# Three GNN layers on one core: the split of the next layer's weights moves from GpSimd to ScalarE and VectorE

## The chip, the cores and the metric

The kernel runs on one core of a Trainium2 chip. The metric is the device time of one execution in microseconds, the median of several runs. Below, TensorE is PE (its weight loads PEld), VectorE is DVE, ScalarE is ACT, GpSimd is POOL, and SyncE (SP) issues most DMAs.

## The reference, cut to what matters

There are B = 64 graphs of 128 nodes with 256 features. Three layers of the same form are applied, each with its own parameters, and then the input is added and the sum normalised once more:

```python
for l in range(3):
    si = x @ attn_w[l, :256]; sj = x @ attn_w[l, 256:]
    scores = si[:, :, None] + sj[:, None, :] + attn_b[l]
    scores = where(scores >= 0, scores, 0.2 * scores)  # mask: adj + identity > 0
    attn = softmax(where(mask, scores, -inf))
    h = layernorm(x + attn @ x, g1[l], beta1[l])
    ff = gelu(h @ W1[l] + b1[l]) @ W2[l] + b2[l]     # W1 256x1024, W2 1024x256
    x = layernorm(h + ff, g2[l], beta2[l])
return layernorm_plain(x_input + x)
```

## The kernel before, in words

The tensor X holds all graphs in SBUF. Four graphs make a group (512 tokens), so there are NG = 16 groups a layer and U = 48 units, unit u being group u % 16 of layer u // 16. All products run in a split form: a float32 operand is written as a high part, rounded to the matmul's format (`float32r`), and a low part, the difference, and a product is hi*hi + hi*lo + lo*hi. So whoever makes an operand makes two tiles, one by rounding (a copy) and one by subtraction.

The work is a software pipeline written out by hand (`run_steps`, L238): every engine runs the same sequence of steps, each with its own list of calls, and semaphores tie them together. Each engine works strictly in its order. In step t:

- TensorE runs the MLP of unit t: `first_product(t, c)` for c = 0 to 7 (L965), each six matmuls into one of three PSUM tiles `ps_hid`, then `second_product(t, b)` for the four graphs (L983). Between them stand `mix_neighbours(t+1)` (L942, twelve matmuls, behind block 1), `spread_scores(t+2)`, `transpose_z(t+1)` and `transpose_probs(t+2)` (L934). `first_product(t, 0)` waits for `w1_split` and `ht_hi`, and after its four ht_hi matmuls for `ht_lo` (L978). `first_product(t, c)` waits for `act_low(t, c-3)`, since that frees its PSUM tile. `second_product(t, 0)` waits for `w2_split`.
- ScalarE runs `gelu(t, c)` (L575: the Gelu in PSUM, then the rounding to act_hi) eight times, then `x_high(t+2)`, `normalise1(t+1)`, `softmax_numerators(t+2)` (L526), `h_high(t+1)`, `pt_high(t+2)`, `normalise2(t-1)`, and loads the Gelu table again (L587).
- VectorE has `add_mlp(t-1)`, then `act_low(t, 0..7)` (L766) with `statistics2(t-1)`, `add_mix(t+1, 0)`, `add_mix(t+1, 1)` (L724), `compare(t+2)`, `statistics1(t+1)` and the aggregates between them, then `masked_scores(t+2)`, `x_low(t+2)` (L711), `leaky_minimum(t+2)` (L697: a leaky ReLU and a reduction to neg_max), `invert_sums(t+2)`, `token_dots(t+3)` (L652: eight dot products by row), `h_low(t+1)` (L759, makes ht_lo) and `pt_low(t+2)`.
- GpSimd has `scale_residual(t)` (L444), `offsets(t+2)`, `scales1(t+1)`, `scales2(t-1)` (L418), `shift_residual(t)` (L452), `scale_x(t-1)` and `shift_x(t-1)` (L265, L270). The last two update X; the four whole-group passes are multiplications or additions of 128x1024.
- SyncE loads the adjacency matrices, and in step l*16 + 15 the next layer's weights (`load_weights`, L296), each load behind the semaphore of the split before it.

The weights lie in one set of tiles (`w1_raw`, `w1_hi`, `w1_lo`, and the same for w2). The layer's edge lies between step 15 (group 15 of layer 0) and step 16, and again between 31 and 32. There GpSimd makes the new tiles. `split_w1` (L389) stands in step 15 behind `scales2`, as the old W1 is free after the eighth block; `split_w2` (L395) is the first call of step 16, as the old W2 is free after the last second_product. Each is two instructions of 128x2048. `shift_x` of group 14 is put off to step 16. In layer 2 there is no next layer, but an output stage that adds the input and normalises (`out=True`).

The functions that the change touches are `split_w1`, `split_w2` and `step` of GpSimd, `step` of ScalarE and `step` of VectorE.

Of the kernel before, what the change touches and what calls it, by code (L numbers as in the profile page):

```python
# [5 lines left out]
ALU = mybir.AluOpType  # L6
ACT = mybir.ActivationFunctionType
F32 = mybir.dt.float32
# [10 lines left out]
def gnn_layers_resnorm_kernel(nc, x, adj, attn_w, attn_b, W1, b1, W2, b2, g1, beta1, g2, beta2, y_dram):  # L19
# [27 lines left out]
    with ExitStack() as ctx:  # L47
# [326 lines left out]
        def _(pool):  # L374
# [11 lines left out]
                pool.wait_ge(hi_done, n + 1)  # L386
                pool.tensor_tensor(lo, raw, hi.bitcast(F32), ALU.subtract).then_inc(lo_done, 1)

            def split_w1(l):  # L389
                pool.wait_ge(w1_in, 16 * l + 16)  # L390

                hold(pool, hid_mm, l * (NG * KF))
                split(w1_raw[:, :, :], w1_hi[:, :, :], w1_lo[:, :, :], l, w1_hi_done, w1_split)

            def split_w2(l):  # L395
                pool.wait_ge(w2_in, 16 * l + 16)

                hold(pool, mlp_mm, l * (NG * 2))
                split(w2_raw[:, :, :], w2_hi[:, :, :], w2_lo[:, :, :], l, w2_hi_done, w2_split)

            def scales(n, first, moments_done, moments, scratch, norm_step, scratch_used):

# [56 lines left out]
            def start():  # L459
                for tile in (ident, neg_ident):  # L460
                    pool.memset(tile[:, :], 0.0).then_inc(ident_done, 1)
                pool.memset(minus_half[:, :], -0.5).then_inc(norm_const, 1)

                for i, free in enumerate((z2_done, x_step)):
                    pool.memset(res2[:, i:i + 1], 0.0).then_inc(free, 1)
                pool.memset(scratch2[:, 0, 0:1], 0.0).then_inc(norm2_step, 1)
                pool.wait_ge(ident_done, 2)
                for tile, fill in ((ident, 1.0), (neg_ident, -1.0)):
                    pool.affine_select(out=tile[:, :], in_=tile[:, :], compare_op=ALU.not_equal, fill=fill, base=0,
                                       pattern=[[-1, P]], channel_multiplier=1).then_inc(ident_done, 1)  # L470
                pool.wait_ge(norm_const, 1)
                offsets(0)
                split_w1(0)
                offsets(1)
                scales1(0)
                pool.wait_ge(rows_in, 16 * N_ROWS)
                pool.tensor_tensor(c1_rows[:, :, :], c1_rows[:, :, :], b2_rows[:, :, :], ALU.add).then_inc(c1_done, 1)
                split_w2(0)

            def step(t, dots=True, scores=True, mix=True, mlp=True, close=True, out=False, write=False,  # L480
                     next_w1=None, next_w2=None, update=True, before_last=False):
                if next_w2 is not None:
                    split_w2(next_w2)
                if mlp:
                    scale_residual(t)
                if scores:
                    offsets(t + 2)
                if mix:
                    scales1(t + 1)
                if next_w2 is not None:  # L490

                    shift_x(pool, t - 2)
                if close:
                    scales2(t - 1)
                if next_w1 is not None:
                    split_w1(next_w1)
                if mlp:
                    shift_residual(t)
                if out:
                    normalise3(t - 2)  # L500
                if before_last:
                    shift_last_input()
                if close and update and not before_last:
                    scale_x(pool, t - 1)
                    if next_w1 is None:
                        shift_x(pool, t - 1)

            def finish():

# [9 lines left out]
        def _(act):  # L519
# [55 lines left out]
            def gelu(u, c):  # L575
# [6 lines left out]
                act.wait_ge(gelu_done, KF * u + c + 1)  # L582
                act.activation(act_hi[:, c, :], ps_hid[c % 3][:, :], ACT.Copy).then_inc(act_hi_done, 1)  # L583

            def load_table(func):

                act.activation(table_junk[:, 0:1], ident[:, 0:1], func)  # L587
# [33 lines left out]
            def step(t, dots=True, scores=True, mix=True, mlp=True, close=True, out=False, write=False,  # L621
                     next_w1=None, next_w2=None, update=True, before_last=False):
                if mlp:
                    for c in range(KF):
                        gelu(t, c)
                if scores:
                    x_high(t + 2)
                if mix:
                    normalise1(t + 1)
                if scores:  # L630
                    softmax_numerators(t + 2)
                if mix:
                    h_high(t + 1)
                if scores:
                    pt_high(t + 2)
                if close and update:
                    normalise2(t - 1)
                if mix:
                    load_table(ACT.Gelu)
# [12 lines left out]
        def _(dve):  # L652
# [113 lines left out]
            def act_low(u, c):  # L766
                dve.wait_ge(act_hi_done, KF * u + c + 1)
                if c == 0:
# [2 lines left out]
                dve.tensor_tensor(act_lo[:, c, :], ps_hid[c % 3][:, :], act_hi[:, c, :].bitcast(F32), ALU.subtract  # L771
                                  ).then_inc(act_lo_done, 1)

            def add_mlp(u):

                dve.wait_ge(q_step, 2 * u + 2)
# [71 lines left out]
            def step(t, dots=True, scores=True, mix=True, mlp=True, close=True, out=False, write=False,  # L848
# [11 lines left out]
                if mix:  # L860
                    add_mix(t + 1, 0)
                low(2)
                if mix:
                    add_mix(t + 1, 1)
                low(3)
# [20 lines left out]
                    x_low(t + 2)  # L886
                if scores:
                    leaky_minimum(t + 2)
                if out:
                    statistics3(t - 2)  # L890
                    if scores:
# [175 lines left out]
```

## Time and profile before

| | |
|---|---|
| time, median of 3 runs | 1326.3 us (1326.06 to 1326.61) |
| profiled execution | span 1323.2 us from the first to the last instruction; the page has no other time of it |
| PE busy | 1246.7 us, 94% |
| ACT busy | 1067.6 us, 81% |
| DVE busy | 1042.6 us, 79% |
| POOL busy | 836.9 us, 63% |
| DMA | 47.22 MB, mean 36 GB/s |
| mean granted TensorE clock | 0.983 |

All times in the trace are microseconds from the start of the span. Idle time of an engine is told by what ended it: `[11.99 <-DVE ht_lo L763]` is an idle time of 11.99 us that the instruction of line 763 on DVE ended. A line of the timeline merges neighbouring instructions of one kind, with their count behind the x. The names of tiles leave their numbers out: w_raw, w_hi and w_lo stand for the tiles of W1 and of W2, ps_hid for any of the three, res for res1 or res2.

### The profile page before, as it was taken

Reading aid. Unit: us, or ns where it says so; the run is one execution under the profiler, and the core shown is the slowest. Engines: PE = TensorE matmul, PEld = TensorE weight load, DVE = VectorE, ACT = ScalarE, POOL = GpSimd, SP = SyncE. Lnnn points to the kernel's source line nnn. Section 1 sums busy time; section 2 is a strip of 40 time slices with the busy share of each in tenths; the row PEclk is TensorE's granted clock in tenths of the full one; section 3 lists DMA queues with packets and bytes.
Section 4 is the critical chain, followed back from the end, with each engine's and each line's share of the span. In section 5 each row is a group of like instructions: output and inputs, shape, how many; then the busy total and the mean of one; then the engine's idle time right before and its main releaser. Section 6 shows DMA issues by size and latency. Waiting matters only on the chain.

```text
span 1323.2 us, 28854 instructions
## 1 busy us (share of the span) xinstructions
PE 1246.7 (94%) x8256; PEld 1138.1 (86%) x8256; DVE 1042.6 (79%) x2794; ACT 1067.6 (81%) x1917; POOL 836.9 (63%) x916
## 2 busy tenths in 40 slices
PE   1899999999999789999999999969999999999993
PEld 1798999999899679999899999958899999989983
DVE  6777777777777887877777777787789889889856
ACT  1878888888888668888888888857888888888871
POOL 4445656656565846556565655675577777777776
PEclk9999999999999989999999999989999999999997
DMA  8600000000002000000000000200111111112111
GB/s 235 199 9 16 8 8 8 16 8 8 16 8 71 9 9 8 16 8 8 16 8 8 8 16 8 71 8 8 33 56 40 40 63 55 40 50 69 43 54 64
DMA packets 60899, 47.22 MB, mean 36 GB/s; under 512 B 6464, under 2 KB 59456, under 8 KB 60864
## 3 DMA queue, kind: packets, MB, share of 16 engines
q1 hardware_dynamic: 54112, 42.74, 10.3%
q10 hardware_dynamic: 6752, 4.08, 1.1%
q8 instruction: 14, 0.23, 0.1%
q14 instruction: 21, 0.17, 0.0%
HBM read 38.42 MB, written 8.39 MB: 35 GB/s over the span
## 4 chain that ended last, share of the span: by engine, by line
PE 91%; issue 3%; DVE 2%; ACT 1%; ACTq 1%; POOL 1%; DMA 0%; DVEq 0%; POOLq 0%; SPq 0%
PE ps_hid L976 27%; PE ps_hid L980 14%; PE ps_mlp L999 13%; PE ps_mlp L995 13%; PE ps_mlp L994 13%; PE ps_mix L920 5%; PE ps_mix L961 3%; PE ps_scores L939 1%; PE ps_scores L930 1%; ACTq L594 1%; DVE dot_junk L667 1%; ACT z L547 0%; POOL w_raw L429 0%; POOL scratch L411 0%; DVE x_lo L715 0%
## 5 line engine op out<-in xcount | busy, mean ns | idle before, releaser
L994 PE MATMUL ps_mlp<-w_hi,act_hi 128*128 128x256 f32 x1536 | 384.3, 289 | 0.0
L580 ACT ACTIVATE ps_hid<-ps_hid,b_cols 128x512 f32<-128x512 f32 x384 | 254.2, 662 | 148.3 <-PE ps_hid L980 122.7
L995 PE MATMUL ps_mlp<-w_lo,act_hi 128*128 128x256 f32 x1536 | 372.6, 281 | 0.0
L771 DVE TENSOR_TENSOR act_lo<-ps_hid,act_hi 128x512 fp32r<-128x512 f32 x384 | 258.5, 684 | 144.6 <-ACT act_hi L583 139.5
L995 PEld LDWEIGHTS ps_mlp<-w_lo,act_hi 128*128 128x128 f32 x1536 | 289.7, 189 | 0.1
L994 PEld LDWEIGHTS ps_mlp<-w_hi,act_hi 128*128 128x128 f32 x1536 | 289.2, 188 | 0.1
L980 PE MATMUL ps_hid<-ht_lo,w_hi 128*128 128x512 f32 x768 | 242.4, 397 | 24.0 <-DVE ht_lo L763 24.0
L976 PE MATMUL ps_hid<-ht_hi,w_hi 128*128 128x512 f32 x768 | 241.9, 396 | 3.0 <-ACT ht_hi L573 1.9
L976 PE MATMUL ps_hid<-ht_hi,w_lo 128*128 128x512 f32 x768 | 242.1, 396 | 0.0
L583 ACT ACTIVATE act_hi<-ps_hid 128x512 fp32r<-128x512 f32 x384 | 230.0, 599 | 12.1
L268 POOL TENSOR_TENSOR X<-X,g_rows (+2 forms) x46 | 110.6, 2405 | 176.5 <-ACT X L547 176.4
L999 PE MATMUL ps_mlp<-w_hi,act_lo 128*128 128x256 f32 x1536 | 213.8, 282 | 0.0
L980 PEld LDWEIGHTS ps_hid<-ht_lo,w_hi 128*128 128x128 f32 x768 | 145.3, 190 | 60.1 <-DVE ht_lo L763 26.2
L999 PEld LDWEIGHTS ps_mlp<-w_hi,act_lo 128*128 128x128 f32 x1536 | 195.6, 188 | 0.0
L976 PEld LDWEIGHTS ps_hid<-ht_hi,w_lo 128*128 128x128 f32 x768 | 145.3, 189 | 34.0
L380 POOL TENSOR_SCALAR offset<-offset,neg_si 128x128 f32<-128x128 f32 x192 | 71.6, 373 | 157.0 <-DVE offset L685 143.4
L976 PEld LDWEIGHTS ps_hid<-ht_hi,w_hi 128*128 128x128 f32 x768 | 138.7, 189 | 28.9 <-issue 2.2
L411 POOL TENSOR_TENSOR scratch<-scratch,minus_half 128x4 f32<-128x4 f32 x112 | 151.9, 1356 | 9.3
L742 DVE BATCH_NORM_STATS2 stats<-res 128x6 f32<-128x256 f32 x384 | 134.0, 412 | 0.0
L449 POOL TENSOR_TENSOR q<-z,g_rows 128x1024 f32<-128x1024 f32 x48 | 115.5, 2405 | 19.9 <-DVE res L781 19.9
L456 POOL TENSOR_TENSOR q<-q,c_rows 128x1024 f32<-128x1024 f32 x48 | 116.1, 2419 | 1.8
L273 POOL TENSOR_TENSOR X<-X,beta_rows (+2 forms) x46 | 110.4, 2399 | 10.0 <-POOL X L268 9.5
(69 smaller groups left out, 2030.0 us busy)
## 6 DMA issues: line engine op xcount, KB each, us to landing
adj_in<-in_adj_dram SPq DMA_DIRECT2D x47, 256.0 KB, 2.8
w_raw<-in_x_dram SPq DMA_DIRECT2D x15, 512.0 KB, 3.5
out_dram<-w_raw SPq DMA_DIRECT2D x15, 512.0 KB, 3.3
X<-in_x_dram SPq DMA_DIRECT2D x1, 6144.0 KB, 24.1
w_raw<-in_L_gnn_W_dram SPq DMA_DIRECT2D x4, 1024.0 KB, 6.1
w_raw<-in_L_gnn_W_dram ACTq DMA_DIRECT2D x2, 1024.0 KB, 9.9
X<-in_x_dram SPq DMA_DIRECT2D x3, 512.0 KB, 4.6
X<-in_x_dram SPq DMA_DIRECT2D x1, 1024.0 KB, 14.6
```

The lines of the kernel that those rows point to most:

```text
L411: pool.tensor_tensor(rstd, var, minus_half[:, :], ALU.pow).then_inc(norm_step, 1)
L449: pool.tensor_tensor(by_graph(q[:, :]), by_graph(z1[:, :]), rows4(g1_rows, u), ALU.mult).then_inc(q_step, 1)
L456: pool.tensor_tensor(by_graph(q[:, :]), by_graph(q[:, :]), rows4(c1_rows, u), ALU.add).then_inc(q_step, 1)
L580: act.activation(ps_hid[c % 3][:, :], ps_hid[c % 3][:, :], ACT.Gelu, bias=col(b1_cols, u, c)).then_inc(gelu_done, 1)
L583: act.activation(act_hi[:, c, :], ps_hid[c % 3][:, :], ACT.Copy).then_inc(act_hi_done, 1)
L742: dve.bn_stats(stats[:, b, :], src(b)).then_inc(stats_done, 1)
L771: dve.tensor_tensor(act_lo[:, c, :], ps_hid[c % 3][:, :], act_hi[:, c, :].bitcast(F32), ALU.subtract).then_inc(act_lo_done, 1)
L976: pe.matmul(dst, w[:, k, cols], ht_hi[:, k, :], start=(n + k == 0), stop=False)
L980: last = pe.matmul(dst, w1_hi[:, k, cols], ht_lo[:, k, :], start=False, stop=(k == KD - 1))
L994: pe.matmul(dst, act_hi[:, c, tok], w2_hi[:, c, :], start=(c == 0), stop=False)
L995: pe.matmul(dst, act_hi[:, c, tok], w2_lo[:, c, :], start=False, stop=False)
L999: last = pe.matmul(dst, act_lo[:, c, tok], w2_hi[:, c, :], start=False, stop=(c == KF - 1))
```

## The change

GpSimd keeps the split of layer 0's weights, in the start. At the two later edges ScalarE makes the high parts with one ACTIVATE (Copy) each and VectorE the low parts with one subtraction each. `w1_high` stands in step 15 on ScalarE behind the eighth Gelu, `w1_low` on VectorE behind `leaky_minimum`. `w2_high` stands in step 16 behind the second Gelu, `w2_low` behind `act_low(2)` and ahead of `add_mix(t+1, 1)`. `shift_x` of group 14 goes back to step 15.

```diff
--- before.py
+++ after.py
@@ -386,17 +386,13 @@
                 pool.wait_ge(hi_done, n + 1)
                 pool.tensor_tensor(lo, raw, hi.bitcast(F32), ALU.subtract).then_inc(lo_done, 1)
 
-            def split_w1(l):
-                pool.wait_ge(w1_in, 16 * l + 16)
-
-                hold(pool, hid_mm, l * (NG * KF))
-                split(w1_raw[:, :, :], w1_hi[:, :, :], w1_lo[:, :, :], l, w1_hi_done, w1_split)
-
-            def split_w2(l):
-                pool.wait_ge(w2_in, 16 * l + 16)
-
-                hold(pool, mlp_mm, l * (NG * 2))
-                split(w2_raw[:, :, :], w2_hi[:, :, :], w2_lo[:, :, :], l, w2_hi_done, w2_split)
+            def split_w1():
+                pool.wait_ge(w1_in, 16)
+                split(w1_raw[:, :, :], w1_hi[:, :, :], w1_lo[:, :, :], 0, w1_hi_done, w1_split)
+
+            def split_w2():
+                pool.wait_ge(w2_in, 16)
+                split(w2_raw[:, :, :], w2_hi[:, :, :], w2_lo[:, :, :], 0, w2_hi_done, w2_split)
 
             def scales(n, first, moments_done, moments, scratch, norm_step, scratch_used):
 
@@ -470,30 +466,23 @@
                                        pattern=[[-1, P]], channel_multiplier=1).then_inc(ident_done, 1)
                 pool.wait_ge(norm_const, 1)
                 offsets(0)
-                split_w1(0)
+                split_w1()
                 offsets(1)
                 scales1(0)
                 pool.wait_ge(rows_in, 16 * N_ROWS)
                 pool.tensor_tensor(c1_rows[:, :, :], c1_rows[:, :, :], b2_rows[:, :, :], ALU.add).then_inc(c1_done, 1)
-                split_w2(0)
+                split_w2()
 
             def step(t, dots=True, scores=True, mix=True, mlp=True, close=True, out=False, write=False,
                      next_w1=None, next_w2=None, update=True, before_last=False):
-                if next_w2 is not None:
-                    split_w2(next_w2)
                 if mlp:
                     scale_residual(t)
                 if scores:
                     offsets(t + 2)
                 if mix:
                     scales1(t + 1)
-                if next_w2 is not None:
-
-                    shift_x(pool, t - 2)
                 if close:
                     scales2(t - 1)
-                if next_w1 is not None:
-                    split_w1(next_w1)
                 if mlp:
                     shift_residual(t)
                 if out:
@@ -502,8 +491,7 @@
                     shift_last_input()
                 if close and update and not before_last:
                     scale_x(pool, t - 1)
-                    if next_w1 is None:
-                        shift_x(pool, t - 1)
+                    shift_x(pool, t - 1)
 
             def finish():
 
@@ -581,6 +569,18 @@
                                ).then_inc(gelu_done, 1)
                 act.wait_ge(gelu_done, KF * u + c + 1)
                 act.activation(act_hi[:, c, :], ps_hid[c % 3][:, :], ACT.Copy).then_inc(act_hi_done, 1)
+
+            def w1_high(l):
+                act.wait_ge(w1_in, 16 * l + 16)
+
+                hold(act, hid_mm, l * (NG * KF))
+                act.activation(w1_hi[:, :, :], w1_raw[:, :, :], ACT.Copy).then_inc(w1_hi_done, 1)
+
+            def w2_high(l):
+                act.wait_ge(w2_in, 16 * l + 16)
+
+                hold(act, mlp_mm, l * (NG * 2))
+                act.activation(w2_hi[:, :, :], w2_raw[:, :, :], ACT.Copy).then_inc(w2_hi_done, 1)
 
             def load_table(func):
 
@@ -623,6 +623,10 @@
                 if mlp:
                     for c in range(KF):
                         gelu(t, c)
+                        if next_w2 is not None and c == 1:
+                            w2_high(next_w2)
+                if next_w1 is not None:
+                    w1_high(next_w1)
                 if scores:
                     x_high(t + 2)
                 if mix:
@@ -770,6 +774,16 @@
                     need(dve, mlp_mm, 2 * u)
                 dve.tensor_tensor(act_lo[:, c, :], ps_hid[c % 3][:, :], act_hi[:, c, :].bitcast(F32), ALU.subtract
                                   ).then_inc(act_lo_done, 1)
+
+            def w1_low(l):
+                hold(dve, w1_hi_done, l + 1)
+                dve.tensor_tensor(w1_lo[:, :, :], w1_raw[:, :, :], w1_hi[:, :, :].bitcast(F32), ALU.subtract
+                                  ).then_inc(w1_split, 1)
+
+            def w2_low(l):
+                hold(dve, w2_hi_done, l + 1)
+                dve.tensor_tensor(w2_lo[:, :, :], w2_raw[:, :, :], w2_hi[:, :, :].bitcast(F32), ALU.subtract
+                                  ).then_inc(w2_split, 1)
 
             def add_mlp(u):
 
@@ -860,6 +874,8 @@
                 if mix:
                     add_mix(t + 1, 0)
                 low(2)
+                if next_w2 is not None:
+                    w2_low(next_w2)
                 if mix:
                     add_mix(t + 1, 1)
                 low(3)
@@ -886,6 +902,8 @@
                     x_low(t + 2)
                 if scores:
                     leaky_minimum(t + 2)
+                if next_w1 is not None:
+                    w1_low(next_w1)
                 if out:
                     statistics3(t - 2)
                     if scores:
```

## Rows read from the trace of the kernel before

**Rows 1.** The page: busy time of each engine, share of the span, instructions.

```profile
PE 1246.7 (94%) x8256; PEld 1138.1 (86%) x8256; DVE 1042.6 (79%) x2794; ACT 1067.6 (81%) x1917; POOL 836.9 (63%) x916
```

**Rows 2.** The chain that ended last: start, us, engine, tile, line.

```profile
430.88 1.43 PE ps_mix L920 x12
...
446.32 1.66 ACT prob L533 x8
...
470.51 2.34 PE ps_mix L920 x12
...
497.51 1.43 PE ps_mix L920 x12
```

**Rows 3.** TensorE's timeline: start, us, operation [idle before it <- releaser].

```profile
427.93 0.62 PE L976 MATMUL ps_hid<-ht_hi,w_hi 128*128 128x512 f32 x2
...
437.71 0.62 PE L976 MATMUL ps_hid<-ht_hi,w_hi 128*128 128x512 f32 x2
...
450.36 0.60 PE L939 MATMUL ps_scores<-ident,prob 128*128 128x128 f32 x4
...
453.64 0.63 PE L976 MATMUL ps_hid<-ht_hi,w_hi 128*128 128x512 f32 x2
...
466.73 1.22 PE L980 MATMUL ps_hid<-ht_lo,w_hi 128*128 128x512 f32 x2 [11.99 <-DVE ht_lo L763]
```

**Rows 4.** VectorE's timeline, at the first edge, and two steps later.

```profile
443.33 1.22 DVE L715 TENSOR_TENSOR x_lo<-X,x_hi 128x1024 fp32r<-128x1024 f32 x1
...
444.47 0.68 DVE L700 SCALAR_TENSOR_TENSOR neg_scores<-neg_scores 128x512 f32<-128x512 f32 x1
...
448.38 4.31 DVE L667 SCALAR_TENSOR_TENSOR dot_junk<-X,wi_rows 128x256 f32<-128x256 f32 x1 [0.20 <-issue]
...
459.65 4.70 DVE L667 SCALAR_TENSOR_TENSOR dot_junk<-X,wj_rows 128x256 f32<-128x256 f32 x1
...
515.18 0.43 DVE L667 SCALAR_TENSOR_TENSOR dot_junk<-X,wi_rows 128x256 f32 x1 [0.37 <-issue]
...
518.09 1.22 DVE L763 TENSOR_TENSOR ht_lo<-ps_mix,ht_hi 128x1024 fp32r<-128x1024 f32 x1
```

**Rows 5.** GpSimd's timeline at the first edge.

```profile
441.36 1.04 POOL L411 TENSOR_TENSOR scratch<-scratch,minus_half 128x4 f32<-128x4 f32 x1
...
443.49 1.96 POOL L411 TENSOR_TENSOR scratch<-scratch,minus_half 128x4 f32<-128x4 f32 x1
...
447.81 4.59 POOL L387 TENSOR_TENSOR w_lo<-w_raw,w_hi 128x2048 fp32r<-128x2048 f32 x1
```

**Rows 6.** ScalarE's timeline at the first edge.

```profile
441.99 1.05 ACT L524 ACTIVATE x_hi<-X 128x1024 fp32r<-128x1024 f32 x1
...
451.00 0.60 ACT L542 ACTIVATE pt_hi<-ps_scores 128x512 fp32r<-128x512 f32 x1 [0.64 <-PE ps_scores L939]
...
451.49 2.07 ACT L547 ACTIVATE X<-res,scratch 128x256 f32<-128x256 f32 x4
...
454.87 0.20 ACT L587 ACTIVATE table_junk<-ident 128x1 f32<-128x1 f32 x1
```

**Rows 7.** Window 458 to 462: busy time by engine, granted clock, DMA share, GB/s.

```profile
458.00:462.00 4.00, 0.00 (x0) 0.00 (x0) 4.00 (x3) 0.00 (x0) 3.92 (x2) 0.60 0.00 0
```

**Rows 8.** Groups of instructions by form: busy us, mean ns, idle before.

```profile
L771 DVE TENSOR_TENSOR act_lo<-ps_hid,act_hi 128x512 fp32r<-128x512 f32 x384 | 258.5, 684 | 144.6 <-ACT act_hi L583 139.5
...
L580 ACT ACTIVATE ps_hid<-ps_hid,b_cols 128x512 f32<-128x512 f32 x384 | 254.2, 662 | 148.3 <-PE ps_hid L980 122.7
...
L732 DVE SCALAR_TENSOR_TENSOR res<-ps_mix,row_inv,X 128x256 f32<-128x256 f32 x192 | 83.1, 474 | 0.0
```

**Rows 9.** Timeline of all engines in step 1, two lines of it.

```profile
56.53 2.41 POOL L456 TENSOR_TENSOR q<-q,c_rows 128x1024 f32<-128x1024 f32 x1
...
57.41 2.60 DVE L715 TENSOR_TENSOR x_lo<-X,x_hi 128x1024 fp32r<-128x1024 f32 x1
```

**Rows 10.** SyncE's timeline in step 15: the loads of the next weights.

```profile
416.08 0.42 SPq L302 DMA_DIRECT2D w_raw<-in_L_gnn_W_dram  x1
```

## The prediction

> **What bounds the kernel now.** The busy shares come first: TensorE (PE) is busy 94% of the span [rows 1], and VectorE and ScalarE are well below it, so outside the head and tail only a hole in TensorE's work is worth looking for. The chain of waits, read in time, shows where the holes are. The twelve mixing matmuls start once per step. A step takes 453.64 - 427.93 = 25.71 us [rows 3], but from the start of one mixing at the edge to the next are 470.51 - 430.88 = 39.63 us, and the following takes 497.51 - 470.51 = 27.00 us [rows 2]. So one layer's edge costs 13.9 + 1.3 = **15.2 us**. The second edge repeats it 426.7 us later to within 0.02 us: 30.4 us in all, the most that this change can give back.
>
> TensorE's timeline names the wait: after the four matmuls that need only ht_hi, it stands 11.99 us for ht_lo [rows 3]. VectorE's timeline shows why ht_lo is late. The first dot product takes 4.31 us [rows 4] where an undisturbed one takes 0.43 [rows 4], and it ends just as GpSimd's 4.59 us subtraction of the weights ends [rows 5]. Four more dots behave alike, one behind each further GpSimd pass (the shift, the scale, the second rounding, the second subtraction): VectorE gets in one dot between two passes. I call it the convoy. It keeps five dots some 14 us too long. While TensorE stands, its granted clock falls from 1.00 (2.4 GHz) to a mean of 0.60 in the stretch 458 to 462 [rows 7], on its way to the lower level of 0.50 (1.2 GHz), and the matmuls behind the wait take 1.22 us for two where 0.63 is usual [rows 3]; the twelve mixing matmuls take 2.34 instead of 1.43 us [rows 2]. The clock explains 13.9 + 1.3 - 12.0 = 3.2 us but for the 0.4 us of other small delays: 2.8 us.
>
> **The change, part by part.** Off GpSimd, at each edge, go two roundings and two subtractions, and the shift of group 14 returns to its usual place. With them goes the convoy's cause; this gives back 15.2 us if nothing else takes its place. Onto ScalarE go two copies of 128x2048, onto VectorE two subtractions of 128x2048; the first pair is in step 15, the second in step 16. (Times below are those of the trace before, first edge.) The layer-0 splits and all DMAs stay. The wait for the weights costs nothing: SP issued the load at 416.08 [rows 10], 26 us before the first use. The next load waits for w1_split and w2_split, which are signalled hundreds of us ahead of it.
>
> *Sizes.* A 128x512 copy takes 0.60 us and a 128x1024 one 1.05 [rows 6]; by that slope 128x2048 takes 1.9 us and delays ScalarE by 1.8 (doubling 1.05 gives the upper bound 2.1, the slope of the streams alone 1.7). VectorE's subtraction takes 0.684 us for 512 [rows 8] and 1.22 for 1024 [rows 4]: 2.3 us for 2048 by slope, 2.4 by doubling. As no such wide form is on VectorE here, I keep GpSimd's 4.59 as the far end, for the rivals.
>
> *Step 15, ScalarE and GpSimd.* w1_high takes the place where x_high started, 441.99 [rows 6], so x_high ends at 444.85 instead of 443.04. x_low was already running at 443.33 [rows 4] and held GpSimd's power instruction, which took 1.96 us at 443.49 instead of its usual 1.04 [rows 5]. With x_low gone from there, GpSimd ends scales2 0.9 us sooner and starts shift_residual's 2.4 us pass at about 444.87; x_low comes at 444.95 and waits. The trace has this very meeting in step 1: the pass at 56.53 for 2.41 us, x_low at 57.41 for 2.60 in place of 1.22 [rows 4, 9]. So x_low ends near 448.4, the leaky minimum and the reduction at 449.7, and w1_low runs 449.6 to 451.9.
>
> *Step 15, the path.* The exponentials start at 449.75 instead of 446.32 [rows 2] and end near 451.35. TensorE's transposes of them stood at 450.36 [rows 3]: **1.0 us** lost. From the exponentials' start to normalise2 lie 451.49 - 446.32 = 5.17 us, less 0.64 that was a wait for TensorE [rows 2, 6]: normalise2 now at 454.2, the Gelu table ready 3.58 us later (451.49 to 454.87 + 0.20 [rows 6]), at 457.8. VectorE: the reciprocal at 451.9, the dots 0.4 later and 518.09 - 515.18 = 2.91 us long [rows 4], h_low to 456.4. TensorE wants ht_lo 0.93 us into the step, at 453.64 + 1.0 + 0.93 = 455.6: another **0.9 us**, 1.9 so far.
>
> *Step 16.* From 457.8, two Gelus of 0.66 [rows 8] and two copies of 0.60 put w2_high at 460.25, Gelu 2 behind it at 462.05, act_low(2) at 463.5 and w2_low at 464.1 to 466.35. Behind it on VectorE stand add_mix(17, 1), two additions of 0.47 [rows 8], and act_low(3), which ends at 467.7. Who waits for that is the seventh of the eight hidden blocks, which TensorE would start at 437.71 + 25.71 = 463.42 [rows 3] and now starts at 467.8: **4.4 us** behind in all, 2.5 of them in this step. From there it is level: act_low(4) is done before the eighth block wants it, the aggregates come 0.2 us later than usual against the block while normalise1 has over 1 us to spare, and step 17 loses its 1.3 us.
>
> *Sum.* 15.2 - 4.4 = 10.8 us at each edge, 21.6 in all. The profiled execution's span is 1323.2 us and the median of the runs 1326.3; I carry the 3.1 us between them unchanged. Span 1301.6, time **1304.7 us**.
>
> *The lock against the rows.* Rows 9 show a GpSimd pass holding x_low. The leaky minimum, however, ran its normal 0.68 us at 444.47 inside the power instruction's 1.96 us [rows 4, 5]. The Trainium skill (SBUF — State Buffer, Who interferes with whom) says that whoever issues first has the shared pair "for the whole instruction". By the page the leaky minimum is held whichever of x_low and the pass comes first, and the loss stays at 4.4 to 4.6 us; by the row it can slip past, if x_low is first, and the loss is 3.1 us. They meet within 0.1 us, so that order is not sure.
>
> **The rivals.**
> *No meeting.* x_low starts ahead of the pass and the leaky minimum slips in. Then the exponentials wait only for w1_high, 1.8 us late: Gelu 0 at 456.3, the seventh block at 466.5, 3.1 us lost, 1302.1 us. For it: the margin of 0.1 us and the row at 444.47. Against: step 1. Chance 0.17.
> *Small losses.* The subtraction and copy are shorter than I take them, or VectorE catches up: 2.2 us lost or less, 1300.3 us. Chance 0.06.
> *The clock falls.* TensorE stands about 2 us ahead of the seventh block. Its clock in the trace fell some 4 us into the 12 us stand [rows 7], which speaks against; there is no 2 us stand in mid-layer to look at, so it stays possible. At the price of before, 2.8 us an edge: 1310.3 us. Chance 0.14.
> *w2_low meets the scale pass of step 16.* GpSimd waits for normalise2's end (456.3), then makes three passes of 2.4 us, of the form in rows 9: the last, scale_residual(16), ends at 464.1, the moment w2_low starts. If the passes slip by a few tenths behind VectorE, w2_low is held up to 2.3 us: 1309.3 us. Chance 0.11.
> *Slower: the convoy comes back.* GpSimd's next passes start at 456.7, 1.5 us after the dots end. If w1_low takes over 3.8 us (GpSimd's took 4.59 [rows 5]), three dots fall under the scale and the shift and h_low ends near 463.0, 6.6 us later; w2_low adds 2.3 more, and a clock that falls as before but over more busy matmuls costs about 5. 4.4 + 6.6 + 2.3 + 5.0 = 18.3 us an edge, 3.1 more than before: 1332.5 us. Against: the slope of the two rows, 1.05 ns a column. Chance 0.04.
> *No change.* The convoy isn't the cause, ht_lo is late for another reason: 1326 us. Against: each long dot ends with a GpSimd pass. Chance 0.03. Somewhere between 1313 and 1323 us, from several of these at once: 0.05.
>
> **How the numbers follow.** The forecast has 0.40 and gives the time, 1304.7. The range goes from the small losses, 1300.3, to the clock case with a copy at its upper bound, 1311.5; it leaves out half of the small losses, the mixed cases, no change and slower, somewhat under 2 in 10. A measurement of this kernel tells apart about 0.2%, 2.7 us. Faster 0.93, same 0.03, slower 0.04.
>
> **What would show it right or wrong.** On VectorE at the edge: no dot above 0.5 us, x_lo near 3.5 us in step 15, w_lo at 2.3 us. On ScalarE: two copies of 1.9 us. On TensorE: in place of 11.99 us, waits of about 1.0 (exponentials), 0.9 (ht_lo) and 2.1 to 2.5 us (act_lo, seventh block), granted clock 1.00 throughout, mixing starts 27.6 and 28.2 us apart in place of 39.63 and 27.00. I am wrong if a dot is still held, if the clock falls, or if the loss per edge is outside 2.2 to 8.

## The result and the profile after

The changed kernel takes 1306.4 us (median of 4 runs, 1305.84 to 1307.04) against 1326.45 us for the kernel before on the same chip: a ratio of 0.9853, interval 0.9841 to 0.9865, 20.1 us less. The forecast was 1304.7 us, the range 1300.3 to 1311.5.

The page of the changed kernel, its head and its busy shares (compare [rows 1]):

```profile
span 1304.1 us, 28858 instructions
...
PE 1245.5 (96%) x8256; PEld 1136.4 (87%) x8256; DVE 1022.9 (78%) x2798; ACT 1073.4 (82%) x1921; POOL 808.9 (62%) x908
```

TensorE does the same work, the span is 19.1 us shorter. Its timeline shows where (start, us, operation, idle time before it and what ended that); the first mixing matmul of a step stands for the step.

```profile
432.28 0.28 PE L938 MATMUL ps_mix<-x_hi,pt_hi 128*128 128x256 f32 x1
...
453.05 0.65 PE L957 MATMUL ps_scores<-ident,prob 128*128 128x128 f32 x4 [0.68 <-ACT prob L521]
...
459.56 0.28 PE L938 MATMUL ps_mix<-x_hi,pt_hi 128*128 128x256 f32 x1
...
469.02 1.22 PE L994 MATMUL ps_hid<-ht_hi,w_hi 128*128 128x512 f32 x2 [2.00 <-DVE act_lo L775]
...
489.39 0.28 PE L938 MATMUL ps_mix<-x_hi,pt_hi 128*128 128x256 f32 x1
...
849.46 0.28 PE L938 MATMUL ps_mix<-x_hi,pt_hi 128*128 128x256 f32 x1
...
876.72 0.28 PE L938 MATMUL ps_mix<-x_hi,pt_hi 128*128 128x256 f32 x1
...
886.19 0.73 PE L994 MATMUL ps_hid<-ht_hi,w_hi 128*128 128x512 f32 x2 [2.00 <-DVE act_lo L775]
...
905.01 0.28 PE L938 MATMUL ps_mix<-x_hi,pt_hi 128*128 128x256 f32 x1
```

The 11.99 us wait for ht_lo [rows 3] is gone. The first mixing matmuls now start 27.28 and 29.83 us apart at the first edge and 27.26 and 28.29 at the second, with a usual step at 25.72. So the edges lose 5.67 and 4.11 us where each lost 15.2 [rows 2], 20.6 us less in all. The difference of the spans is 1.5 us smaller because this execution began later: step 1's first mixing matmul starts at 72.20 us, in the one of before at 70.64. The issue of b1's DMAs on ScalarE is longer there (10.32 us instead of 8.34), which may be the reason; that isn't shown. It is no effect of the change: in the changed kernel's second profile (after_again) the matmul stands at 70.53.

Two long waits are left in each edge, 0.68 us for the exponentials and 2.00 us for act_low. VectorE's timeline shows what makes them (its last two lines come later in step 16):

```profile
446.54 3.37 DVE L719 TENSOR_TENSOR x_lo<-X,x_hi 128x1024 fp32r<-128x1024 f32 x1 [1.55 <-ACT x_hi L512]
...
451.15 2.28 DVE L780 TENSOR_TENSOR w_lo<-w_raw,w_hi 128x2048 fp32r<-128x2048 f32 x1
...
455.83 0.42 DVE L671 SCALAR_TENSOR_TENSOR dot_junk<-X,wj_rows 128x256 f32<-128x256 f32 x1
...
456.31 1.21 DVE L767 TENSOR_TENSOR ht_lo<-ps_mix,ht_hi 128x1024 fp32r<-128x1024 f32 x1
...
465.21 2.37 DVE L785 TENSOR_TENSOR w_lo<-w_raw,w_hi 128x2048 fp32r<-128x2048 f32 x1
...
468.30 0.67 DVE L775 TENSOR_TENSOR act_lo<-ps_hid,act_hi 128x512 fp32r<-128x512 f32 x1
...
476.27 1.22 DVE L719 TENSOR_TENSOR x_lo<-X,x_hi 128x1024 fp32r<-128x1024 f32 x1
477.40 2.89 DVE L704 SCALAR_TENSOR_TENSOR neg_scores<-neg_scores 128x512 f32<-128x512 f32 x1
```

Here x_lo takes 3.37 us instead of 1.22 [rows 4], no dot is above 0.42 us, the two low parts of the weights take 2.28 and 2.37 us, and act_low(3) at 468.30 comes behind the second. GpSimd's and ScalarE's timelines at the same place:

```profile
445.06 1.04 POOL L407 TENSOR_TENSOR scratch<-scratch,minus_half 128x4 f32<-128x4 f32 x1
...
446.44 2.39 POOL L452 TENSOR_TENSOR q<-q,c_rows 128x1024 f32<-128x1024 f32 x1
...
463.03 2.41 POOL L445 TENSOR_TENSOR q<-z,g_rows 128x1024 f32<-128x1024 f32 x1
...
476.29 3.45 POOL L452 TENSOR_TENSOR q<-q,c_rows 128x1024 f32<-128x1024 f32 x1
```

```profile
443.56 1.91 ACT L577 ACTIVATE w_hi<-w_raw 128x2048 fp32r<-128x2048 f32 x1
...
451.27 0.40 ACT L521 ACTIVATE prob<-neg_scores,neg_max 128x128 f32<-128x128 f32 x1 [1.59 <-DVE neg_max L707]
...
461.48 1.91 ACT L583 ACTIVATE w_hi<-w_raw 128x2048 fp32r<-128x2048 f32 x1
```

The power instruction is back at 1.04 us (it took 1.96 [rows 5]), and the pass of shift_residual starts at 446.44, 0.10 us ahead of x_lo: the meeting of step 1 [rows 9], as forecast.

A second meeting wasn't forecast, and it answers a question that the prediction left open. At 476.27 the next x_lo starts 0.02 us ahead of shift_residual's next pass. It takes its usual 1.22 us and the pass is held (3.45 us instead of 2.39). But once x_lo has ended, the pass runs and the leaky minimum (line 704), VectorE's next instruction, is held in turn: 2.89 us instead of 0.68, to 480.29, 0.55 us behind the end of the pass. The profile lists no wait of TensorE there.

One row speaks against the forecast. The two matmuls at 469.02 take 1.22 us, the two at 886.19 only 0.73. The windows of the first edge (busy time by engine, then granted clock, DMA share, GB/s):

```profile
468.00:470.00 2.00, 0.98 (x2) 0.84 (x3) 2.00 (x4) 0.45 (x1) 0.19 (x1) 0.75 0.00 0
470.00:472.00 2.00, 2.00 (x6) 1.59 (x5) 2.00 (x14) 0.00 (x0) 1.30 (x4) 0.50 0.45 129
472.00:474.00 2.00, 2.00 (x12) 1.64 (x11) 1.18 (x3) 1.52 (x3) 1.51 (x3) 0.90 0.04 11
```

The granted clock falls to its lower level (0.50 is 1.2 GHz) for 3.4 us, in the first edge only. That costs 5.67 - 4.11 = 1.6 us.

### The profile page after: what moved, and what is told of

Its sections match the earlier page's. It is cut to its first block and busy times, and to the rows that moved or that the text cites. A ratio compares the mean times of both kernels' runs of the same rounds, so it can differ in the third digit from the quotient of the medians.

```text
span 1304.1 us, 28858 instructions
## 1 busy us (share of the span) xinstructions
PE 1245.5 (96%) x8256; PEld 1136.4 (87%) x8256; DVE 1022.9 (78%) x2798; ACT 1073.4 (82%) x1921; POOL 808.9 (62%) x908
```

## The experiments

In what follows the loss of a step is the time between its first mixing matmul and the next step's, less 25.72 us. The kernel before had medians of 1323.7 to 1324.2 us on the chips of these runs, 2.3 to 2.8 us below the 1326.45 us of the first result, so each version is compared with it there. Expectations in absolute microseconds (e1, e2, e3, e4) were worked out from the first result and have to be read as differences to it.

| run | median us | ratio to before, interval | loss of step 15, 16, first edge | second edge |
|---|---|---|---|---|
| before | 1323.7 to 1324.2 | | 13.9, 1.3 | 13.9, 1.3 |
| after_again | 1304.4 | 0.9849 (0.9833 to 0.9866) | 1.6, 4.1 | 1.5, 4.1 |
| e1_x_first | 1301.4 | 0.9834 (0.982 to 0.9847) | 0.3, 2.3 | 0.3, 3.9 |
| e2_w2_early | 1300.5 | 0.9824 (0.981 to 0.9837) | 1.5, 1.5 | 1.6, 1.5 |
| e3_w2_low_short | 1299.2 | 0.9815 (0.98 to 0.983) | 1.6, 0.8 | 1.6, 0.8 |
| e9_w2_low_half | 1300.6 | 0.9822 (0.9808 to 0.9835) | 1.6, 1.5 | 1.6, 1.5 |
| e4_before_short_sub | 1296.0 | 0.9788 (0.9773 to 0.9803) | 0.3, 0.4 | 0.3, 0.3 |
| e8_before_write_only | 1296.0 | 0.9787 (0.9772 to 0.9802) | 0.3, 0.3 | 0.3, 0.3 |
| e6_w1_moved_only | 1307.4 | 0.9868 (0.9841 to 0.9895) | 1.5, 4.3 | 1.5, 5.1 (+0.8 in step 33) |
| e7_w2_moved_only | 1320.2 | 0.9968 (0.9955 to 0.9981) | 10.1, 2.5 | 10.0, 2.2 |
| e5_x_first_w2_early | 1297.4 | 0.9797 (0.9784 to 0.9811) | 0.3, 1.2 | 0.3, 1.2 |
| e10_w1_behind_norm1 | 1297.5 | 0.9798 (0.9784 to 0.9811) | 0.0, 1.5 | 0.0, 1.5 |

In all of these runs but after_again the gain in time is 0.4 to 1.6 us below what the edges give back by their profiles, out of the 30.4 us of the kernel before. The kernel before has a profile only from the first result, so where the rest lies stays open.

### Is the convoy the cause? e4 and e8

Two of the five long dots of the kernel before, and the two GpSimd passes that they meet (the shift of the residual and the scale of X):

```profile
452.62 2.60 DVE L667 SCALAR_TENSOR_TENSOR dot_junk<-X,wi_rows 128x256 f32<-128x256 f32 x1
...
455.15 2.55 DVE L667 SCALAR_TENSOR_TENSOR dot_junk<-X,wi_rows 128x256 f32<-128x256 f32 x1
```

```profile
452.36 2.57 POOL L456 TENSOR_TENSOR q<-q,c_rows 128x1024 f32<-128x1024 f32 x1
454.89 2.52 POOL L268 TENSOR_TENSOR X<-X,g_rows 128x1024 f32<-128x1024 f32 x1
```

Each dot ends 0.3 us behind its pass. Is that what makes ht_lo late? The first test is the kernel before with GpSimd's two subtractions at the later edges cut to an eighth:

```diff
-                pool.tensor_tensor(lo, raw, hi.bitcast(F32), ALU.subtract).then_inc(lo_done, 1)
+                pool.tensor_tensor(lo[:, :, 0:cols], raw[:, :, 0:cols], hi.bitcast(F32)[:, :, 0:cols], ALU.subtract).then_inc(lo_done, 1)
```

> The kernel before, with GpSimd's two subtractions at each later edge cut to one eighth, 256 of 2048 columns (the rest of the low parts is left out), the roundings whole and every instruction in its place. Theory (the convoy: each dot waits for a whole GpSimd pass): with the long passes gone only the first dot is held, by shift_residual's pass, ht_lo is at most 0.3 us late, and what stays is the x_low held in step 17, 1.3 us; 1.5 to 2.5 us per edge instead of 15.2: about 1300 us. Rival (ht_lo is late for another reason than the shared access of VectorE and GpSimd): 1326 us, the 12 us wait stays. Between them, if only the length of the two passes counts and not the alternation, the wait shrinks by 8 us, to 4: 1308 us or so.

1296.0 us, 27.7 under the kernel before: nearly all of the edges' 30.4 us comes back, with every other instruction in its place. An edge loses 0.7 us, less than the expected 1.5 to 2.5, for one term: x_low of the next step is held here too, 2.88 us instead of 1.22, but the steps lose only 0.3 and 0.4 us. The 1.3 us that I had set for it were, in the kernel before, mostly the slow clock's 0.9 us on the mixing matmuls [rows 2]. The rival is out.

Then the low parts filled by a memset, which writes as much and reads nothing:

```diff
+            def fill(raw, hi, lo, n, hi_done, lo_done):
+                pool.tensor_scalar(hi, raw, 1.0, 0.0, ALU.mult, ALU.add).then_inc(hi_done, 1)
+                pool.memset(lo.bitcast(F32), 0.0).then_inc(lo_done, 1)
```

> The kernel before, in which GpSimd at the later edges fills each low part with zeros (a memset of 128x2048, which reads nothing) in place of the subtraction, so the low parts of the weights are left out at layers 1 and 2. The memset should take about 1.8 us by 0.20 us for 128 columns. Theory A (VectorE is held only by GpSimd instructions that read SBUF): the dots under the memset take their 0.42 us, only the one that meets shift_residual's pass is held; under 1.5 us per edge, 27 us under the kernel before, much as with the short subtraction. Theory B (any GpSimd access holds VectorE): the first dot under the memset takes about 1.3 us or more and the next is held by shift_residual's pass; 2 to 4 us per edge, 22 to 26 us under the kernel before.

1296.0 us, 27.8 under. The memset takes 1.81 us, more than twice the short subtraction's 0.74, and the time is the same. VectorE's and GpSimd's timelines:

```profile
448.95 0.42 DVE L672 SCALAR_TENSOR_TENSOR dot_junk<-X,wi_rows 128x256 f32<-128x256 f32 x1
...
449.65 2.60 DVE L672 SCALAR_TENSOR_TENSOR dot_junk<-X,wj_rows 128x256 f32<-128x256 f32 x1
```

```profile
447.56 1.81 POOL L392 MEMSET w_lo<- 128x2048 f32 x1
449.34 2.63 POOL L461 TENSOR_TENSOR q<-q,c_rows 128x1024 f32<-128x1024 f32 x1
```

The dots under the memset (447.56 to 449.37) take 0.42 us; the one that meets the pass behind it takes 2.60 and ends 0.28 us behind it. Theory A holds: in these rows a GpSimd instruction that reads SBUF holds a VectorE instruction with two SBUF inputs, and one that only writes doesn't. The Trainium skill (SBUF — State Buffer, Who interferes with whom) states the same, that such a VectorE instruction contends with a GpSimd instruction that reads SBUF, not with one that only writes it; the trace agrees, 2.60 against 0.42 us.

### Each half of the change alone: e6 and e7

In e6 only W1's split is moved and W2's stays on GpSimd, in e7 the other way round. GpSimd's calls stand where they stood before, in e6 the shift of group 14 too. In short, against the changed kernel:

```diff
 e6: step 16
-                            w2_high(next_w2)
-                    w2_low(next_w2)
+                if next_w2 is not None:
+                    split_w2(next_w2)
 e7: step 15
-                    w1_high(next_w1)
-                    w1_low(next_w1)
+                if next_w1 is not None:
+                    split_w1(next_w1)
```

> Only W1's split is moved (ScalarE and VectorE as in the changed kernel); W2's stays on GpSimd at the head of step 16, with the shift of group 14 put off as before. Theory: the convoy is gone, since GpSimd has no pass between 448 and 456 of the trace before. Step 15 loses the same 1.56 us as the changed kernel. In step 16 GpSimd's split ends at about 466, its later work is 5 us late, so compare's or x_low's two SBUF inputs are held once or twice: 2 to 3 us. Some 4 us per edge, as much as the changed kernel: 18 to 23 us under the kernel before. Rival (W2's split is what makes the convoy, since the two longest dots of 4.3 and 4.7 us are one of each): at least 5 us of the 12 us wait stay, under 12 us better than before.

> Only W2's split is moved; W1's stays on GpSimd behind scales2. Theory: GpSimd's passes from 445.8 to about 457.4 of the trace before remain (rounding, subtraction, shift, scale), so three or four dots are held, ht_lo is 5 to 6 us late, the granted clock falls, and w2_low adds its 2 us: 9 to 11 us per edge, 8 to 12 us under the kernel before. Rival (W1's split alone makes the convoy, every dot after it would be free without W2's): 13 us or more per edge.

Both missed their figures. e6 is 16.8 us under the kernel before (expected 18 to 23; its four runs lie far apart, 1302.05 to 1311.71 us, and its interval, 13.9 to 21.1 us under, reaches into the expected range), e7 only 4.0 (expected 8 to 12). In e7 step 15 loses 10.1 us, as four dots are held; its TensorE and VectorE:

```profile
463.54 1.22 PE L1000 MATMUL ps_hid<-ht_lo,w_hi 128*128 128x512 f32 x2 [8.17 <-DVE ht_lo L771]
```

```profile
449.01 4.31 DVE L675 SCALAR_TENSOR_TENSOR dot_junk<-X,wi_rows 128x256 f32<-128x256 f32 x1 [0.20 <-issue]
...
453.26 2.60 DVE L675 SCALAR_TENSOR_TENSOR dot_junk<-X,wi_rows 128x256 f32<-128x256 f32 x1
...
455.80 2.55 DVE L675 SCALAR_TENSOR_TENSOR dot_junk<-X,wi_rows 128x256 f32<-128x256 f32 x1
...
458.62 2.55 DVE L675 SCALAR_TENSOR_TENSOR dot_junk<-X,wj_rows 128x256 f32<-128x256 f32 x1
```

I had counted the passes of before without its second split; but here the shift of group 14 is back behind the scale, one pass more, and it holds the dot at 458.62. W1's split alone keeps 8.17 us of the 11.99 us wait. In e6 the wait goes from step 15, but GpSimd, late by its split in step 16, meets VectorE a step later:

```profile
477.94 2.24 DVE L679 SCALAR_TENSOR_TENSOR dot_junk<-X,wi_rows 128x256 f32<-128x256 f32 x1 [0.20 <-issue]
...
482.53 2.40 DVE L684 TENSOR_SCALAR neg_si<-si_raw,bias_attn 128x4 f32<-128x4 f32 x1
```

```profile
477.51 2.39 POOL L456 TENSOR_TENSOR q<-q,c_rows 128x1024 f32<-128x1024 f32 x1
482.57 2.34 POOL L268 TENSOR_TENSOR X<-X,g_rows 128x1024 f32<-128x1024 f32 x1 [2.68 <-ACT X L545]
```

```profile
486.12 0.73 PE L1004 MATMUL ps_hid<-ht_lo,w_hi 128*128 128x512 f32 x2 [3.35 <-DVE ht_lo L775]
```

A dot is held by shift_residual's pass and then neg_si, 128x4 numbers and 0.22 us elsewhere, takes 2.40 us beside the scale's pass; TensorE waits 3.35 us for ht_lo. A third part comes without any meeting: normalise1 on ScalarE waits 1.68 us for GpSimd's scales, so the exponentials and with them all dots start some 2 us late. Of the two that the expectation named, compare was held (1.59 us instead of 0.68, at 464.53) and x_low was not (1.21 us). So W1's move takes away most of the loss, and W2's is needed so that GpSimd's lateness doesn't make a small convoy in step 16.

### The meeting in step 15: e1

```diff
-                if next_w1 is not None:
-                    w1_high(next_w1)
                 if scores:
                     x_high(t + 2)
+                if next_w1 is not None:
+                    w1_high(next_w1)
```

> The changed kernel with w1_high one place later on ScalarE, behind x_high, nothing else. Theory (the meeting of x_low with shift_residual's pass costs the step 1.9 us): x_low is again early and holds the power instruction, the pass starts behind the reduction, x_low takes 1.2 us instead of 3.4, the wait for the exponentials (0.68 us in the changed kernel) goes, Gelu 0 comes 1.6 us sooner; normalise1 comes 1.8 us late either way. Some 1.6 us less per edge, 3.2 us in all: about 1303 us against 1306.4. Rival (only ScalarE's extra 1.9 us counts, not the meeting): the order of two instructions on ScalarE changes nothing, 1306.4 us. The other unknown is w1_low, which now comes due just as the pass starts: held, it costs 2.4 us of VectorE's time, of which some 0.3 us reach TensorE.

Step 15 loses 0.3 instead of 1.6 us and step 16 without a fall of the clock 2.3 instead of 2.6: 1.6 us per edge, as the theory had it, and 1301.4 us, 22.2 under the kernel before (the changed one: 19.8 to 20.1). The order of two instructions counts:

```profile
443.81 1.22 DVE L719 TENSOR_TENSOR x_lo<-X,x_hi 128x1024 fp32r<-128x1024 f32 x1
...
446.27 2.28 DVE L780 TENSOR_TENSOR w_lo<-w_raw,w_hi 128x2048 fp32r<-128x2048 f32 x1
```

```profile
446.26 4.54 POOL L452 TENSOR_TENSOR q<-q,c_rows 128x1024 f32<-128x1024 f32 x1
```

x_lo is back at 1.22 us. This time w1_low and the pass start within 0.01 us of each other, VectorE is served and the pass takes 4.54 us, which nobody waits for. So the 2.4 us that the expectation feared for w1_low didn't come.

### The wait for act_low: e3, e9 and e2

```diff
-                dve.tensor_tensor(w2_lo[:, :, :], w2_raw[:, :, :], w2_hi[:, :, :].bitcast(F32), ALU.subtract
+                dve.tensor_tensor(w2_lo[:, 0:1, :], w2_raw[:, 0:1, :], w2_hi[:, 0:1, :].bitcast(F32), ALU.subtract
```

In e9 it is `0:4` in place of `0:1`.

> The changed kernel with w2_low cut to one eighth, 256 of 2048 columns (seven eighths of W2's low part are left out at layers 1 and 2). It takes 0.4 us instead of 2.37. Theory (w2_low's length goes into the wait ahead of the seventh block nearly whole): that wait falls from 2.00 us to 0.2 or so, 1.8 to 2.0 us less per edge, and 1.7 us more at an edge where the granted clock fell: 1301 to 1302.5 us. Rival (the wait comes from ScalarE's w2_high, which delays Gelu 2): the wait stays over 1 us, 1305 us.

> The changed kernel with w2_low cut to half, 1024 of 2048 columns (the other half of W2's low part is left out at layers 1 and 2). Theory 1 (the wait ahead of the seventh block grows with w2_low one to one beyond the slack): 2.00 us at 2.37 us and under 0.1 at 0.4, so 0.8 to 0.9 us at 1.2. Theory 2 (the spread of the changed kernel's runs, 1302.7 to 1307.6 us on this chip, comes from the granted clock, which falls or not at each 2.0 us wait): with a 0.9 us wait it never falls, and the runs lie within 0.6 us of each other, 2.7 us per edge lost, 25 us under the kernel before. Rival to 2 (the spread is the chip's or the start's): the runs spread over 3 us as before.

With 256 columns w2_low takes 0.50 us and the profile lists no wait for act_low; TensorE's starts leave a gap of 0.13 us there. With 1024 columns it takes 1.30 us and the wait is 0.92 us:

```profile
466.38 0.73 PE L994 MATMUL ps_hid<-ht_hi,w_hi 128*128 128x512 f32 x2 [0.92 <-DVE act_lo L775]
```

So 0.13, 0.92 and 2.00 us of wait for 0.50, 1.30 and 2.37 us of w2_low: beyond a slack of 0.37 us its length goes into TensorE's wait one to one, and theory 1 of e9 holds. The step still loses 0.8 us in e3; that much is left to ScalarE's copy and the order, which no run separates. e3 is 24.4 us under the kernel before, as expected (1301 to 1302.5 us against 1326.45 is 24.0 to 25.5). e9 missed its figure: 23.2 us under instead of 25, as an edge loses 3.0 us and not 2.7. A changed edge without a fall of the clock loses 4.1 us, and a wait that is 1.1 us shorter leaves 3.0; I had set it 0.3 too low.

e2 moves w2's pair to where VectorE has an idle time:

```diff
 ScalarE, end of step 15, ahead of load_table(ACT.Gelu)
+                if next_w1 is not None:
+                    w2_high(next_w1)
 VectorE, step 16
                     add_mlp(t - 1)
+                if next_w2 is not None:
+                    w2_low(next_w2)
                 low(0)
```

> The changed kernel with w2_high at the end of step 15 on ScalarE (ahead of the table load) and w2_low ahead of act_low(0) on VectorE, where VectorE has an idle time before its first act_low. Theory (the 2.0 us wait ahead of the seventh block is w2_low standing in a stretch of VectorE without slack): that wait shrinks, but Gelu 0 comes 1.8 us later and w2_low may be held by the scale pass; by hand the seventh block starts 1.0 us sooner, 1304.4 us against 1306.4, and the wait is spread over the fourth to seventh block. Rival (any place in the step costs the same): 1306.4 us. A third: the late Gelu costs more than it gives, 1308 us or more.

1300.5 us, 23.2 under the kernel before. The loss of step 16 is 1.5 us, although the scale pass holds w2_low a little, as feared (2.90 us instead of 2.28), and the wait is split in two:

```profile
461.64 0.73 PE L994 MATMUL ps_hid<-ht_hi,w_hi 128*128 128x512 f32 x2 [0.72 <-DVE act_lo L775]
...
463.55 0.74 PE L994 MATMUL ps_hid<-ht_hi,w_hi 128*128 128x512 f32 x2 [0.26 <-DVE act_lo L775]
```

The gain against a changed kernel without a fall of the clock is 2.6 - 1.5 = 1.1 us per edge, as worked out (1.0).

### The clock: after_again, e1, e2, e9

> The changed kernel once more, to stand beside the others on one chip and to see whether its granted clock falls at the same edge. Expected 20 us under the kernel before. If the clock falls in mid-layer at one or both of the 2.0 us waits, or at none, that fixes 0 to 3.4 us of the difference between the forecast and the result.

In this second profile of the changed kernel the clock falls at both edges:

```profile
467.00:469.00 2.00, 1.65 (x6) 1.31 (x7) 2.00 (x5) 0.00 (x0) 0.74 (x2) 0.82 0.00 1
469.00:471.00 2.00, 2.00 (x6) 1.55 (x5) 1.93 (x13) 1.26 (x2) 1.09 (x4) 0.50 0.47 138
471.00:473.00 2.00, 2.00 (x14) 1.75 (x13) 0.68 (x1) 0.86 (x2) 1.68 (x5) 0.82 0.00 0
...
886.00:888.00 2.00, 2.00 (x7) 1.51 (x6) 2.00 (x13) 0.53 (x1) 1.15 (x4) 0.50 0.44 131
```

The edges lose 5.7 and 5.6 us. The median is 19.8 us under the kernel before, as expected. Its four runs took 1302.66, 1302.78, 1305.98 and 1307.55 us, and the profile is of the third. The two falls are worth 2 x 1.6 = 3.2 us, which is its distance from the two short runs, whose own edges no profile shows. Taking the profiles together: of waits of 2.0 us (after, after_again, e1, two edges each) four of six had the clock fall, of e6's 3.3 us waits one of two, of e7's 1.6 us waits in step 16 neither, and of waits below 1 us (e2, e5, e9, e10) none. It falls at the end of the wait or within 1 us behind it. And the versions without such a wait repeat well: e2's five runs lie within 0.34 us, e9's within 0.45, e5's within 0.50, e10's within 0.62, e3's four within 1.02, while the changed kernel's four lie within 4.9 here, e1's five within 2.2 and e6's four within 9.7. That fits theory 2 of e9, but it isn't proof: the changed kernel's four runs of the first result lie within 1.2 us, the kernel before's nine beside e9 within 2.8, and the falls that profiles show are worth 3.2 us at most. The rest of the spread, such as the 1.57 us more that the changed kernel's slowest run took than its profiled one, has no profile to explain it.

### The better version: e5 and e10

Both edits of e1 and e2 at once:

> Both places of the first two experiments at once: w1_high behind x_high, and w2_high and w2_low ahead of the eighths of the hidden product. Theory (the two losses lie behind one another and are separate): 0.3 us lost in step 15, 1.2 in step 16 where the early w2 alone lost 1.5, 1.5 us per edge against 15.2 before and 4.1 in the changed kernel, and no fall of the granted clock, as no wait reaches 2 us: 27.4 us under the kernel before, 5.2 to 7 under the changed one. Rival (they overlap: Gelu 0 comes sooner, but VectorE or the scale pass then holds w2_low): 3 us per edge, no better than either alone.

```profile
459.93 0.73 PE L994 MATMUL ps_hid<-ht_hi,w_hi 128*128 128x512 f32 x2 [0.40 <-DVE act_lo L775]
...
461.83 0.73 PE L994 MATMUL ps_hid<-ht_hi,w_hi 128*128 128x512 f32 x2 [0.24 <-DVE act_lo L775]
```

1297.4 us, 26.8 under the kernel before and 7.0 under the changed one in the same session; each edge loses 1.5 us and the clock stays up in its profile. The losses are separate, the theory holds; w2_low is held by the scale pass as in e2 (2.91 us), at no more cost than there.

e10 is e5 with w1_high behind normalise1:

> The version with both places improved, with w1_high one place later still, behind normalise1, so that z is on time for TensorE. Theory (the 0.3 us that this version loses in step 15 is TensorE waiting for z): that loss goes to 0.0 or 0.1 us, ScalarE's later work stands where it was; 0.6 us less in all, 27.4 us under the kernel before. Rival (w1_high now ends later than neg_max and w1_low falls behind shift_residual's pass, 2.4 us later, and the dots behind it): ht_lo comes 0.4 us late instead, no gain or 0.5 us worse.

Step 15 loses nothing instead of 0.3 us, so that loss was the wait for z, but w1_low is held by shift_residual's pass (3.35 us) and step 16 gives 0.3 back. 1297.5 us, no gain: the rival's case.

## Why the prediction was right, and where it missed

The sign, the size and the main mechanism came out; the step that failed is the granted clock, and one reading of the rows was wrong. Point by point:

- *The convoy* is what the edge cost. e4 gives back 27.7 of 30.4 us by shortening GpSimd's subtractions alone, and e8 27.8 us with a memset, which reads nothing, in their place.
- *Sizes.* The copies 1.91 us (forecast 1.9), the subtractions 2.28 and 2.37 (2.3).
- *The meeting in step 15* took place, 0.10 us apart (0.08 forecast), x_lo 3.37 us (about 3.5). The block behind the exponentials came 1.2 us late (1.0 forecast; the listed wait is 0.68 us of it) and ht_lo cost another 0.4 us (0.9 forecast), so step 15 lost 1.6 us against 1.9. The rival "no meeting" never occurred as it was put, with w1_high ahead of x_high; e1, which removes the meeting by changing their order, lost 2.6 us in the edge without a fall, where the rival had 3.1.
- *The lock against the rows.* The prediction read from the leaky minimum at 444.47 that it can slip past a GpSimd instruction that x_low holds. It had compared unlike things: that instruction was the power on 128x4 numbers, and beside one of these the leaky minimum ran its 0.68 us in e5 too (at 444.30, the power instruction from 443.33 for 1.95). A pass of 128x1024 is different. In the changed kernel itself x_lo came ahead of one at 476.27, and the leaky minimum behind it took 2.89 us. The same happened once in after_again (2.88 us) and once in e1 (2.89). So the sum of the rival "no meeting", in which it slips in, rests on a step that these rows contradict; the forecast's own sum doesn't use it.
- *Step 16.* w2_low went in behind act_low(2) at 465.21, scale_residual's pass (463.03 for 2.41) ended at 465.44, 0.2 us into it, and TensorE waited 2.00 us (2.1 to 2.5). 4.1 us per edge against 4.4. w2_low's 2.37 us instead of 2.28 is all that the rival "w2_low meets the scale pass" came to.
- *The granted clock* is the step that failed. The forecast had it at 1.00 throughout and gave its fall a chance of 0.14, as it had fallen "some 4 us into the 12 us stand". It fell at a 2.0 us wait, at one of the two edges in the first profile and at both in the second. So the length of the wait before, 12 us, was no guide to how short a wait suffices. The price was mis-sized as well: 1.6 us and not 2.8. The clock was low for 3.4 us of running matmuls here, and for 5.7 us of them in the kernel before (466.7 to 472.4).
- *The sum.* Against the profile's span, forecast 1301.6 and measured 1304.1: +1.6 for the clock, +1.5 for the late start of this execution, -0.6 for the smaller losses. The 3.1 us between span and time, carried over without a reason, were only 2.0 here (1306.09 - 1304.1). By luck that brought the forecast time nearer than its span: 1.7 us off in place of 2.5.

Of the later expectations, e6 and e7 missed for one reason: I kept GpSimd's passes where they were before and didn't count that a pass put back, or pushed later, meets other VectorE work. e9 missed by an error of 0.3 us an edge in its sum.

## What to carry to other kernels

When GpSimd streams SBUF beside VectorE, lay the two timelines side by side and look for VectorE instructions of SBUF data that end just behind a GpSimd pass; short ones in a row are worst, as each can wait for a whole pass (here five dots of 0.42 us took 16.3 us). Work that is moved off GpSimd shifts what is left there, so the next meeting has to be looked for by hand: here a swap of two ScalarE instructions was worth 1.6 us an edge. And put a long instruction of the next stage into a stretch where its engine has idle time, not among producers that each have a few tenths of slack; a wait of 2 us on TensorE cost its clock as well in four of six cases here.

## What the runs showed of the hardware that was not expected

- TensorE's granted clock fell at four of six waits of 2.0 us in three profiles of two kernels (the changed one and e1), after hundreds of us at 1.00, and stayed at 0.50 for 3.4 us each time. At one of two waits of 3.3 us and at both of 1.6 us (e7) it didn't fall, nor at any of 0.96 us and less. Two falls are worth 3.2 us, so one kernel can have executions that far apart; that this made the spread of the runs is likely but not shown.
- A GpSimd memset of 128x2048 doesn't hold VectorE's dots (0.42 us), GpSimd's whole passes over SBUF data do (2.10 to 4.70 us).
- VectorE's 128x4 neg_si, a tensor_scalar of one SBUF tensor, took 2.40 us instead of 0.22 beside a GpSimd pass (e6). The Trainium skill (SBUF — State Buffer, Who interferes with whom) has tensor_scalar among the operations that can contend with GpSimd; this row agrees.
- Who waits is settled by less than 0.1 us, and below 0.05 us the recorded starts don't tell who: with the pass 0.10 us ahead x_lo was held (3.37 us), with x_lo 0.02 us ahead the pass was (3.45). But in e1 the pass is recorded 0.01 us ahead of w1_low and was held (4.54), and in e6 neg_si is recorded 0.04 us ahead of the pass and was held (2.40).
- A GpSimd pass that was held goes on as soon as the VectorE instruction ends, and then holds the next one with two SBUF inputs: the leaky minimum took 2.89 us behind an undisturbed x_lo.
